# One store in ten goes out as 120 lines and 8 lines: a float32 cross-attention kernel with all its transfers on one queue

## The chip, the cores and the metric

The kernel runs on one core of a Trainium2 chip. The metric is the device time of one launch in microseconds (us), lower is better. All inputs lie in HBM when the launch begins, and the output lies in HBM when it ends.

## The reference, cut to what matters

```python
# x: (64, 512, 512) float32, ctx_1024: (64, 77, 512) float32
scores = jnp.einsum('brd,bfd->brf', x, ctx_1024)
weights = jax.nn.softmax(scores, axis=-1)
context = jnp.einsum('brf,bfd->brd', weights, ctx_1024)
return x + context
```

For each of 64 batches, 512 rows attend to 77 keys, and the result is added to the rows. Nothing is scaled and nothing is shared between batches.

## The kernel before, in words

**Data.** The host lays x and the context of a batch side by side, transposed, as `xcT[batch]`: 128 partitions (called lines here) of 2368 float32, 9472 bytes each. Of a line 8192 bytes are x and the rest is the context. One load brings a whole batch into one of ten SBUF slots, `xc_sb0` to `xc_sb9` (batch b lies in slot b mod 10). The result is added in place into the x part of the slot (`x_sb`), and one store writes it back to `outT[batch]`: 128 lines of 8192 bytes.

**Work of a batch.** TensorE (PE) makes the scores (`score`, L263, 64 small matmuls), transposes the context (`turn_ctx`, L273) and the probabilities (`turn_probs`, L283), and makes the weighted sum (`attend`, L296, 8 matmuls). VectorE (DVE) finds the maxima, splits operands into a high and a low part, and adds the weighted sum to x (`add`, L377, four chunks a batch, which count up `chunk_added`). ScalarE (ACT) makes the exponentials and copies out of PSUM. GpSimd (POOL) normalises and rearranges the context.

**Order.** All engines walk the same steps. In step t, PE scores batch t, transposes for t-1 and attends for t-2. The first 3 steps (SP: 13) stand alone, the rest lies in a hardware loop unrolled by ten, and SP has ten more steps and a tail after its loop.

**Transfers.** SP issues every DMA, on one hardware queue. In step t it waits for the four added chunks of batch t-2 and issues its store (L177). Then it issues the load of batch t+5 (L156), which goes into the slot that batch t-5 has used, so SP first waits on `stored[slot]` until the store of batch t-5 has landed. That store was issued three steps earlier. A semaphore such as `stored[s]` or `x_loaded[s]` counts 16 for a landed DMA. Batches 0 to 9 are loaded at once at the start, batch 0 in five pieces (L159, L162). Batches 62 and 63 are stored in four pieces each as their chunks are added (`store_by_chunk`, L168).

Of the kernel before, what the change touches and what calls it, by code (L numbers as in the profile page):

```python
# [41 lines left out]
P = 128  # L42
UNROLL = 10
# [3 lines left out]
DMA = 16  # L47
WARM = 12
KEYS = 77
LINE = 64  # L50


class Batch:
# [10 lines left out]

def cross_attention(nc, xcT, outT):
    B, _, T, C, _ = outT.shape
    K, W = KEYS, xcT.shape[2]
    R = T * P
# [9 lines left out]
    with ExitStack() as stack:  # L78
# [6 lines left out]
        def semaphore(name):  # L85
            return stack.enter_context(nc.semaphore(name))
# [3 lines left out]
        x_sb = [slot[:, 0:T * R].rearrange("p (t c r) -> p t c r", t=T, c=C) for slot in xc_sb]  # L90
# [22 lines left out]
        stored = [semaphore(f"stored{s}") for s in range(UNROLL)]  # L113
# [26 lines left out]
        def steps(engine, step, end, peel=PEEL, rounds=ROUNDS):  # L140

            for t in range(peel):
                step(0, t)
            with engine.Fori(0, rounds) as i:
                for u in range(UNROLL):
                    step(i, peel + u)
            for t in range(peel + rounds * UNROLL, end):
                step(0, t)

        block = stack.enter_context(nc.Block())  # L150

        @block.sync
        def _(sp):
            def load(b):
                if b.offset > 0:
                    sp.dma_start(xc_sb[b.slot][:], xcT[b.index]).then_inc(x_loaded[b.slot], DMA)  # L156
                    return

                sp.dma_start(xc_sb[0][:, T * R:W], xcT[0, :, T * R:W]).then_inc(first_ctx_loaded, DMA)  # L159
                for t in range(T):  # L160
                    rows = slice(t * R, t * R + R)
                    sp.dma_start(xc_sb[0][:, rows], xcT[0, :, rows]).then_inc(first_loaded[t] if t else x_loaded[0], DMA)  # L162

            def store_by_chunk(b):

                for c in range(C):
                    sp.wait_ge(chunk_added, b.index * C + c + 1)
                    sp.dma_start(outT[b.index, :, :, c], x_sb[b.slot][:, :, c]).then_inc(stored[b.slot], DMA)  # L168

            def step(i, t):  # L170
                if t >= B:
                    store_by_chunk(Batch(i, t - 2))
                elif t >= 2:
                    b = Batch(i, t - 2)

                    sp.wait_ge(chunk_added, b.index * C + C)
                    sp.dma_start(outT[b.index], x_sb[b.slot][:]).then_inc(stored[b.slot], DMA)  # L177
                if UNROLL <= t + AHEAD < B:
                    b = Batch(i, t + AHEAD)

                    sp.wait_ge(stored[b.slot], b.round * DMA)
                    load(b)

            for t in range(UNROLL):
                load(Batch(0, t))

            steps(sp, step, peel=PEEL + UNROLL, rounds=ROUNDS - 2, end=B + 2)

            for s in range(UNROLL):
                by_chunk = s in ((B - 2) % UNROLL, (B - 1) % UNROLL)  # L190
                stores = len(range(s, B, UNROLL)) + (C - 1 if by_chunk else 0)
                sp.wait_ge(stored[s], stores * DMA)

        @block.gpsimd
        def _(pool):
# [276 lines left out]
```

## Time and profile before

| | |
|---|---|
| three runs | 368.07, 368.25, 365.75 us; median 368.07 us |
| the profiled execution's own time | 367.38 us |
| its span, first to last instruction | 365.5 us |
| mean granted TensorE clock | 0.989 of full speed |
| busy share: PE, DVE, ACT, POOL | 94%, 76%, 73%, 32% |
| moved by DMA | 144.91 MB, 396 GB/s over the span |
| share of the 16 DMA engines' time taken by the packets of SP's queue | 95.7% |

The profiled execution lies 0.7 us under the median and its span 1.9 us under its own time. PE and the DMA engines are both near full. An average over the span can't tell which of them sets the time in which stretch.

### The profile page before, as it was taken

Reading aid. Unit: us, or ns where it says so; the run is one execution under the profiler, and the core shown is the slowest. Engines: PE = TensorE matmul, PEld = TensorE weight load, DVE = VectorE, ACT = ScalarE, POOL = GpSimd, SP = SyncE. Lnnn points to the kernel's source line nnn. Section 1 sums busy time; section 2 is a strip of 40 time slices with the busy share of each in tenths; the row PEclk is TensorE's granted clock in tenths of the full one; section 3 lists DMA queues with packets and bytes.
Section 4 is the critical chain, followed back from the end, with each engine's and each line's share of the span. In section 5 each row is a group of like instructions: output and inputs, shape, how many; then the busy total and the mean of one; then the engine's idle time right before and its main releaser. Section 6 shows DMA issues by size and latency. Waiting matters only on the chain.

```text
span 365.5 us, 13706 instructions
## 1 busy us (share of the span) xinstructions
PE 342.9 (94%) x5132; PEld 296.2 (81%) x5132; DVE 277.5 (76%) x519; ACT 267.7 (73%) x833; POOL 116.6 (32%) x262
## 2 busy tenths in 40 slices
PE   8799999999999999999999999999999999999953
PEld 6688888888888888888888878778787787887842
DVE  2388888888888888888888787777877878778655
ACT  1787778777887788778877776876867768668650
POOL 1332333323332333233323323323233133232310
PEclk9999999999999999999999999999999999999987
DMA  7999999999999999999999999999999999995547
GB/s 259 425 426 418 421 420 423 426 425 428 426 428 425 428 426 427 428 427 427 427 429 425 424 429 425 426 428 425 426 426 420 410 410 400 402 400 212 238 158 206
DMA packets 22959, 144.91 MB, mean 396 GB/s; under 512 B 2208, under 2 KB 6432, under 8 KB 6944
## 3 DMA queue, kind: packets, MB, share of 16 engines
q1 hardware_dynamic: 22944, 144.71, 95.7%
q8 instruction: 9, 0.15, 0.2%
q14 instruction: 6, 0.05, 0.0%
HBM read 77.59 MB, written 67.11 MB: 396 GB/s over the span
## 4 chain that ended last, share of the span: by engine, by line
PE 52%; DMA 39%; ACT 3%; issue 3%; DVE 1%; SPq 1%; ACTq 0%
PE scores L263 23%; DMA xc_sb<-xcT 23%; PE context L296 18%; DMA outT<-xc_sb 16%; PE pT_ps L283 6%; PE ctx_ps L273 4%; ACT exps L349 2%; DVE xc_sb L377 1%; ACT pT L319 1%; SPq L162 0%; DVE pT L382 0%; SPq L177 0%; SPq L159 0%; DVE inv_sum L410 0%; SPq L156 0%
## 5 line engine op out<-in xcount | busy, mean ns | idle before, releaser
L319 ACT ACTIVATE pT<-pT_ps 96x512 fp32r<-96x512 f32 (+2 forms) x192 | 113.3, 590 | 78.4 <-PE pT_ps L283 76.1
L377 DVE TENSOR_TENSOR xc_sb<-context,xc_sb 128x512 f32<-128x512 f32 x256 | 164.9, 685 | 0.6 <-PE context L296 0.3
L263 PE MATMUL scores<-xc_sb 128*64 128x77 f32 x4096 | 152.3, 231 | 10.6 <-DMA xc_sb<-xcT 10.6
L263 PEld LDWEIGHTS scores<-xc_sb 128*64 128x64 f32 x4096 | 142.3, 136 | 23.5 <-DMA xc_sb<-xcT 16.9
L220 POOL TENSOR_TENSOR probs<-exps,inv_sum 128x308 f32<-128x308 f32 (+1 forms) x128 | 73.4, 596 | 232.1 <-DVE inv_sum L410 136.2
L296 PE MATMUL context<-pT,ctx 128*128 128x512 f32 x512 | 137.4, 411 | 5.0 <-issue 2.7
L296 PEld LDWEIGHTS context<-pT,ctx 128*128 128x128 f32 x512 | 93.5, 193 | 22.7 <-issue 5.4
L349 ACT ACTIVATE exps<-scores,neg_max 128x77 f32<-128x77 f32 x256 | 78.1, 317 | 7.3 <-DVE neg_max L402 7.3
L402 DVE TENSOR_REDUCE neg_max<-scores 128x4 f32<-128x308 f32 x64 | 30.6, 478 | 68.4 <-PE scores L263 68.4
L319 ACT ACTIVATE ctx<-ctx_ps 128x512 fp32r<-128x512 f32 (+1 forms) x128 | 75.6, 591 | 2.3
L349 ACT ACTIVATION_READ_ACCUMULATOR exps<-scores,neg_max 128x1 f32 x256 | 51.4, 201 | 0.0
L382 DVE TENSOR_TENSOR pT<-pT_ps,pT 77x512 fp32r<-77x512 f32 x64 | 43.4, 678 | 6.1 <-ACT pT L319 6.1
L382 DVE TENSOR_TENSOR ctx<-ctx_ps,ctx 77x512 fp32r<-77x512 f32 x64 | 43.3, 677 | 0.1
L283 PE MATMUL pT_ps<-identity,probs 128*128 128x128 f32 x256 | 41.9, 286 | 0.3 <-DVE pT L382 0.3
L273 PEld LDWEIGHTS ctx_ps<-identity,ctx_cols 128*128 128x128 f32 x256 | 31.8, 140 | 9.4 <-issue 0.9
L273 PE MATMUL ctx_ps<-identity,ctx_cols 128*128 128x128 f32 x256 | 38.7, 273 | 0.7 <-DVE ctx L382 0.7
L283 PEld LDWEIGHTS pT_ps<-identity,probs 128*128 128x128 f32 x256 | 26.9, 141 | 6.1 <-issue 0.4
L205 POOL COPY ctx_cols<-xc_sb 128x308 f32<-128x308 f32 x64 | 28.4, 444 | 1.6 <-DMA xc_sb<-xcT 1.6
L206 POOL COPY ctx_cols<-xc_sb 128x180 f32<-128x180 f32 x64 | 21.6, 337 | 0.0
L410 DVE RECIPROCAL inv_sum<-row_sum 128x4 f32<-128x4 f32 x64 | 11.4, 178 | 7.6 <-ACT exps L349 2.7
L245 PE MATMUL context<-ones 128*128 128x512 f32 x12 | 5.0, 595 | 1.5 <-DVE ones L368 1.5
L245 PEld LDWEIGHTS context<-ones 128*128 128x128 f32 x12 | 3.7, 315 | 2.4 <-DVE ones L368 1.5
(11 smaller groups left out, 3.9 us busy)
## 6 DMA issues: line engine op xcount, KB each, us to landing
xc_sb<-xcT SPq DMA_DIRECT2D x63, 1184.0 KB, 18.0
outT<-xc_sb SPq DMA_DIRECT2D x62, 1024.0 KB, 15.4
outT<-xc_sb SPq DMA_DIRECT2D x8, 256.0 KB, 3.2
xc_sb<-xcT SPq DMA_DIRECT2D x4, 256.0 KB, 4.5
xc_sb<-xcT SPq DMA_DIRECT2D x1, 160.0 KB, 2.3
```

The source lines that it names most:

```text
L205: nc.gpsimd.tensor_copy(cols[:, :, 0:K], source[:])
L206: nc.gpsimd.tensor_copy(cols[:, :, K:K + Z], source[:, :, Q:K]).then_inc(ctx_cols_ready, 1)
L220: last = nc.gpsimd.tensor_tensor(probs[b.parity][:, :, cols], source, scale.to_broadcast(list(source.shape)), ALU.mult)
L263: last = nc.tensor.matmul(tiles(scores[b.parity])[h, t, :], x_sb[b.slot][:, t, c, h], ctxT_sb[b.slot][:, c, :], start=(c == 0), stop=(c == ...
L273: last = nc.tensor.transpose(ctx_ps[:, c * P:(c + 1) * P], ctx_cols[b.parity][:, c, :], identity[:])
L283: last = nc.tensor.transpose(pT_ps[:, t * P:(t + 1) * P], probs[b.parity][:, t, :], identity[:])
L296: last = nc.tensor.matmul(context[c][:], ctx[b.parity][n][:, c * P:(c + 1) * P], pT[b.parity][n][:], start=(n == 0), stop=(n == 1))
L319: return nc.scalar.activation(out, in_, ACT.Copy)
L349: last = nc.scalar.activation(exps[s][:, r, :], tiles(scores[s])[:, r, :], ACT.Exp, bias=neg_max[s][:, r:r + 1], accum_out=row_sum[s][:, r ...
L377: nc.vector.tensor_tensor(x, context[c][:].rearrange("p (t r) -> p t r", t=T), x, ALU.add).then_inc(chunk_added, 1)
L382: return nc.vector.tensor_tensor(out, value, high.bitcast(F32), ALU.subtract)
L402: nc.vector.tensor_reduce(neg_max[b.parity][:], tiles(scores[b.parity]), AX.X, ALU.max, negate=True).then_inc(neg_max_ready, 1)
```

## The change

The store of a batch that lies in slot 5 is cut by lines: lines 0 to 119 go out as one DMA, and lines 120 to 127 as a second one right behind it. Both count up `stored[5]`, so whoever waits for that slot waits for 32 a round where it was 16. Batches 5, 15, 25, 35, 45 and 55 lie in slot 5 and are stored whole, so six stores of the 62 whole ones are cut. Bytes, order, loads and all compute are the same.

```diff
+SPLIT = 5
+BULK = 120
...
+        def stores_of(slot):
+            return 2 if slot == SPLIT else 1
...
+            def store(b):
+                out, x = outT[b.index], x_sb[b.slot]
+                for lines in (slice(0, BULK), slice(BULK, P)) if b.slot == SPLIT else (slice(0, P),):
+                    sp.dma_start(out[lines], x[lines]).then_inc(stored[b.slot], DMA)
...
-                    sp.dma_start(outT[b.index], x_sb[b.slot][:]).then_inc(stored[b.slot], DMA)
+                    store(b)
...
-                    sp.wait_ge(stored[b.slot], b.round * DMA)
+                    sp.wait_ge(stored[b.slot], b.round * stores_of(b.slot) * DMA)
...
-                stores = len(range(s, B, UNROLL)) + (C - 1 if by_chunk else 0)
-                sp.wait_ge(stored[s], stores * DMA)
+                whole = len(range(s, B, UNROLL)) - by_chunk
+                sp.wait_ge(stored[s], (whole * stores_of(s) + by_chunk * C) * DMA)
```

SP's queue inside its loop, before, where the store of slot 5 stands between the loads into slots 1 and 2. A row ISA is a wait or a register step, `outT<-xc_sb` is a store, `xc_sb<-xcT` a load, and 128x2048 are the lines and the float32 of each:

```order
40 L177 DMA outT<-xc_sb 128x2048
41 L156 ISA [waits stored1]
42 L156 DMA xc_sb<-xcT 128x2368
43 L176 ISA
44 L177 ISA [waits chunk_added]
45 L177 DMA outT<-xc_sb 128x2048
46 L156 ISA [waits stored2]
47 L156 DMA xc_sb<-xcT 128x2368
```

The same place of SP's queue after:

```order
42 L161 ISA [waits stored1]
43 L161 DMA xc_sb<-xcT 128x2368
44 L186 ISA
45 L172 ISA [waits chunk_added]
46 L172 DMA outT<-xc_sb 120x2048
47 L172 ISA
48 L172 DMA outT<-xc_sb 8x2048
49 L161 ISA [waits stored2]
50 L161 DMA xc_sb<-xcT 128x2368
```

One DMA and one register step come in ahead of the next load's wait. The same stands once ahead of the loop (batch 5) and once behind it (batch 55). On the other engines no instruction moves.

## Rows read from the trace of the kernel before

**Rows 1.** The page: TensorE's line, and the span in 40 equal slices.
```profile
PE 342.9 (94%) x5132; PEld 296.2 (81%) x5132; DVE 277.5 (76%) x519; ACT 267.7 (73%) x833; POOL 116.6 (32%) x262
...
PEclk9999999999999999999999999999999999999987
DMA  7999999999999999999999999999999999995547
```

**Rows 2.** Stretches: length, busy us (x count) of five engines, PEclk, DMA share, GB/s.
```profile
100.00:140.00 40.00, 40.00 (x602) 34.76 (x598) 33.09 (x62) 31.79 (x103) 13.05 (x29) 1.00 1.01 426
...
205.00:250.00 45.00, 42.04 (x642) 36.31 (x641) 34.45 (x65) 33.30 (x104) 14.48 (x32) 1.00 1.01 426
250.00:300.00 50.00, 46.46 (x714) 40.06 (x715) 38.19 (x71) 37.46 (x117) 16.30 (x36) 1.00 1.01 419
300.00:323.00 23.00, 21.53 (x330) 18.54 (x327) 17.40 (x33) 16.65 (x52) 7.24 (x16) 1.00 1.01 405
```

**Rows 3.** The chain that ended last, in order of time: start us, us, what.
```profile
20.34 2.31 PE scores L263 x64
...
181.33 2.31 PE scores L263 x64
188.19 19.22 DMA xc_sb<-xcT
207.45 2.38 PE scores L263 x64
...
342.96 2.38 PE scores L263 x64
```

**Rows 4.** What SP waited for, 100 to 140 us and then 205 to 323 us.
```profile
SPq L177 <- DVE xc_sb L377: 27.5, 7, 4.1
...
SPq L177 <- DVE xc_sb L377: 60.9, 21, 3.1
SPq L156 <- DMA outT<-xc_sb: 34.0, 20, 1.9
```

**Rows 5.** The stores: all issues, then issue to landing 100 to 140, 205 to 323.
```profile
L177 SPq DMA_DIRECT2D outT<-xc_sb x62: 332/338/353, 21.3 to 352.2; - x62
...
DMA to landing us min/median/max: 10.9/12.8/13.9
...
DMA to landing us min/median/max: 18.7/19.0/19.1
```

**Rows 6.** The page: packets, queues, and the DMAs issued.
```profile
DMA packets 22959, 144.91 MB, mean 396 GB/s; under 512 B 2208, under 2 KB 6432, under 8 KB 6944
...
q8 instruction: 9, 0.15, 0.2%
...
xc_sb<-xcT SPq DMA_DIRECT2D x63, 1184.0 KB, 18.0
outT<-xc_sb SPq DMA_DIRECT2D x62, 1024.0 KB, 15.4
outT<-xc_sb SPq DMA_DIRECT2D x8, 256.0 KB, 3.2
xc_sb<-xcT SPq DMA_DIRECT2D x4, 256.0 KB, 4.5
xc_sb<-xcT SPq DMA_DIRECT2D x1, 160.0 KB, 2.3
```

**Rows 7.** The DMA engines, 337.5 to 338.8 us, 40 slices of 0.0325 us.
```profile
GB/s 0 0 0 0 0 0 0 0 252 0 0 0 0 0 0 0 0 0 0 252 0 0 0 0 0 0 0 0 0 0 252 0 0 0 0 0 0 0 0 0
DMA packets 3, 0.02 MB, mean 19 GB/s; under 512 B 0, under 2 KB 0, under 8 KB 0
```

**Rows 8.** The DMA engines, 326 to 343 us, 40 slices of 0.425 us.
```profile
DMA  8999999999412111597997800000009979970100
GB/s 348 408 411 414 416 433 395 433 458 395 183 80 96 58 77 77 212 463 311 523 389 311 334 22 22 19 39 19 19 19 424 504 311 485 427 311 22 45 19 19
```

**Rows 9.** TensorE in order of time, from 342.96 us, with the idle time before.
```profile
342.96 2.38 PE L263 MATMUL scores<-xc_sb 128*64 128x77 f32 x64 [0.36 <-DMA xc_sb<-xcT]
...
350.51 3.65 PE L296 MATMUL context<-pT,ctx 128*128 128x512 f32 x8 [2.31 <-DVE xc_sb L377]
...
357.25 3.65 PE L296 MATMUL context<-pT,ctx 128*128 128x512 f32 x8 [2.65 <-issue]
```

## The prediction

> **What bounds the kernel now.** I read the page first, and it leaves two candidates: PE is busy 94% of the span and the DMA engines are at 9 in nearly every slice [rows 1]. An average can't choose, so next comes the chain that ended last, in order of time. Up to 181 us it is PE alone: the scores of one batch start at 20.34 us, those of another at 181.33 us, and 31 steps of 5.193 us lie between [rows 3]. At 188 us the chain jumps to a load that takes 19.22 us to land, and from there on it goes from load to store to load. The last scores, of batch 63, start at 342.96 us, the ones at 207.45 us are those of batch 39, so a step now takes 135.51 / 24 = 5.646 us. That is 0.45 us over what PE needs. The kernel has two stages, PE's and then DMA's.
>
> Is DMA's stage limited by bandwidth? A batch moves 128 x (9472 + 8192) bytes = 2.261 MB. At the 426 GB/s of the full stretches [rows 2] that is 5.31 us a step, not 5.65. At 5.65 us it is 400 GB/s, and the rate does fall to 405 [rows 2]. So late in the run some engines stand still part of the time while SP waits 1.7 us a step (34.0 us in 20 waits) for a store to land [rows 4]. Those stores take 19.0 us to land where they took 12.8 us early on, when no load waited for one [rows 4, 5].
>
> Engines that idle while a transfer is late mean that the work is uneven among them. The end of the stage shows how. By 330.3 us the rate collapses from about 400 to under 100 GB/s, and yet the load of batch 63, issued earlier, is not in until 342.96 us [rows 3, 8]. In the quiet stretch of 337.5 to 338.8 us exactly three packets of 8 KB start, 11 slices apart, which is 0.358 us: one engine of the sixteen, alone, working off what the fifteen others have long finished [rows 7]. The kernel waits for **one slow engine**. Full-rate engines need 8192 bytes / (426 / 16 GB/s) = 0.308 us for such a packet.
>
> How the lines are dealt can be counted. There are 63 + 62 + 8 + 4 + 1 = 138 DMAs and 2208 packets under 512 bytes, which is 16 a DMA: an end mark of each engine [rows 6]. So each DMA of 128 lines gives 8 lines to each of 16 engines. The slow one gets as many as any. Over a step its 141,312 bytes take 5.646 us, 25.0 GB/s where the others reach 26.6.
>
> **The change, part by part.**
>
> (1) The 120 lines. At 8 lines an engine they fill fifteen engines and leave one with nothing. The left-out engine is spared 8 packets of 8 KB in each of six stores. If it is the slow one, a packet is worth between 0.308 us (full rate) and 0.358 us [rows 7]; six stores spare it 6 x 8 x 0.308 = 14.8 to 17.2 us. All six come before the load of batch 63 in the queue.
>
> (2) The 8 lines. The likeliest dealing is one line to each of eight engines: 6 x 0.308 = 1.8 us more for those by the end. The bound on the other side is all eight lines on one engine, 14.8 us for it; the bound below is nothing, if they fall to engines with time to spare. I take 1.8 us, since every DMA in the trace is dealt as widely as its lines allow.
>
> (3) SP. One more issue of 0.338 us [rows 5] in six steps, 2 us in all, and behind it stands the load of the batch five steps ahead. While loads are asked for that early, 0.34 us is no loss: in 100 to 140 us SP waits 3.9 us a step for DVE's adds [rows 4]. With that cover gone (a load that is late anyway) it would cost 0.34 us at each of the last splits, under 1 us.
>
> (4) The wait for slot 5 asks for both pieces. The second is queued right behind the first and lands with it or 0.3 us later; behind that wait stand one load and the stores after it. Nothing, by the same cover.
>
> What is late next? Spared 14.8 to 17.2 us, the slow engine has no need of more than 11.0 us (below), so at least 3.8 us, more than one split store's worth, may be wasted on early splits, when it isn't behind much. The fifteen others: 64 loads of 1.212 MB and the 57 stores ahead of the last load make 137.4 MB, at 426 GB/s 322.5 us; with 2 us of start and 1.8 us from (2) they have batch 63 in at 326 us. Compute: PE at its 5.193 us a step starts the scores of batch 63 at 181.33 + 29 x 5.193 = **331.93 us**. So PE ends last, and by 5.6 us over the fifteen. That it can keep 5.193 us under full DMA load is what it does from 20 to 181 us.
>
> The gain is 342.96 - 331.93 = 11.0 us. What follows batch 63's scores, 365.5 - 342.96 = 22.5 us, is compute with gaps of its own and the chunk stores, and I leave it as it is. The clock could give something back there: it is 1.00 in every stretch of rows 2, and in the tail eight matmuls take 3.65 us [rows 9], about twice what they take on the chain at full clock; that is 1.2 GHz for 2.4, after PE had stood idle 2.3 and 2.65 us. These gaps remain, so I keep the 3.65 us; the low end holds 3.6 us in case both recover.
>
> Sum: the profiled execution's 367.38 - 11.0 = 356.4 us; against the median of 368.07 us, 357.0 us. That is the forecast.
>
> **Which engine is left out** decides it, and the rows can't name engines. What they say is that the slow one is one and the same over the whole stage and gets the same 8 lines as the others. I hold that the cut-off end of the dealing order, the engine of lines 120 to 127, is likelier to be the odd one than any in the middle, and give it three chances in four; that is a judgement and the weakest link.
>
> On this the Trainium skill speaks. "DMA: Bandwidth & Descriptors", in "Why a DMA increments its semaphore by 16 and not by 1", says that a DMA runs on the largest number of engines up to 16 that divides its line count, and on this kind of queue on the lowest-numbered ones: 15 engines for 120 lines and the first eight for 8. The 16 end marks a DMA agree for 128 lines; no 120 is in this trace. The same page, "Latency and other measured facts", has engines 7 and 15 as usually slower than the others. By 15 the change would give the 357.0 us above. By 7 it would give the 370 us of the first rival.
>
> **The rivals.**
>
> (a) *The slow engine is one that gets the eight lines.* Nothing is taken from it and six lines are added, 6 x 0.308 to 0.358 = 1.8 to 2.1 us, all on the path, since its backlog is what SP and PE wait for in the whole second stage: 368.07 + 2.0 = 370.1 us, slower than before. For it: nothing in the rows tells one engine from another. It passes 1% (3.7 us) only if the slow engine gets two lines or more of the eight; with all eight it is 15 to 17 us, 384 us. Chance 0.12 for one line, 0.03 for more.
>
> (b) *Neither part touches the slow engine's share*: it sits among the seven that get 8 of the 120 lines and none of the 8, or the 120 lines are dealt differently than I think. 368 us. Chance 0.05.
>
> (c) *Relieved, but something else holds.* The load of a step waits for the store of three steps before, 3 x 5.19 = 15.6 us. Store latency was at 12.8 us in 100 to 140 us [rows 5] and the fifteen engines' own 5.31 us a step is still 0.12 us over PE's. If their queue fills too, the steps after 181 us take 5.31 + 0.03 us: batch 63 at 181.33 + 29 x 5.34 = 336.2 us, 361.3 us in all. It would also come out so if the early splits are wasted. Chance 0.06.
>
> (d) *The slow engine is late because it fetches code.* The instruction queue takes 0.2% of sixteen engines' 365.5 us, 11.7 us in all [rows 6], the size of the loss, and if one engine does all of it the change relieves or misses it just the same. It only alters why, not how much, and has no chance of its own.
>
> **How the numbers follow.** 357.0 us has 0.74, (c) 0.06, (a) 0.12 and 0.03, (b) 0.05. The range reaches from the forecast with the clock's 3.6 us, 353.4, to (c) with some 2 us for the bounds of (2) and (3), 364.0; that holds 0.80. Faster by over 1%, which is about what a measurement of this kernel can tell from none, 0.79; slower by over 1% 0.03; the rest, 0.18.
>
> **What the profile after would show.** PE's scores 5.19 us apart to the end; no wait of L161 for a store in 205 to 323 us, or nearly none; store latency staying under 15.6 us; 426 GB/s up to some 325 us and then a fall without a lone engine behind it; end marks of 15 and 8 for the two pieces, so that packets under 512 bytes go from 2208 to 2208 + 6 x (15 + 8 - 16) = 2250. If (a), the same picture as before with the last scores at 345 us. What would make me wrong is above all the identity of the engine; next, a store of 120 lines that is dealt on fewer than fifteen engines.

## The result, and the profile after

The change makes the kernel slower: 372.82 us (372.47 to 373.21, 4 runs) against 367.73 us (365.75 to 368.25, 4 runs), a ratio of 1.0157 with a 95% interval of 1.0129 to 1.0184. The forecast was 357.0 us with a range of 353.4 to 364.0, and it had the kernel faster, not slower. The profiled execution took 372.47 us, with a span of 370.7 us.

The page after: packets and queue (against [rows 6]).

```profile
DMA packets 23001, 144.91 MB, mean 391 GB/s; under 512 B 2250, under 2 KB 6474, under 8 KB 6986
...
outT<-xc_sb SPq DMA_DIRECT2D x6, 960.0 KB
...
outT<-xc_sb SPq DMA_DIRECT2D x6, 64.0 KB
```

There are 2250 packets under 512 bytes, 42 more than before, which is 6 x (15 + 8 - 16). So the lines are dealt as the prediction had it: 120 lines on fifteen engines, 8 lines on eight. Two kernels further down count each part by itself: the 120 lines alone give 2202 such packets (6 x (15 - 16) from 2208), the 8 lines alone 2256 (6 x 8).

The chain that ended last, after: start us, us, what (against [rows 3]).

```profile
165.98 2.31 PE scores L273 x64
172.31 17.83 DMA outT<-xc_sb
190.30 19.63 DMA xc_sb<-xcT
209.97 2.38 PE scores L273 x64
...
255.56 2.38 PE scores L273 x64
...
302.66 2.38 PE scores L273 x64
308.92 19.10 DMA outT<-xc_sb
328.04 20.05 DMA xc_sb<-xcT
348.13 2.38 PE scores L273 x64
```

The picture is that of before. The chain leaves PE three steps earlier (its last scores ahead of the DMA stage start at 165.98 us in place of 181.33), and the last scores start at 348.13 us where they started at 342.96. That is 5.17 us, the whole of the loss; the 22.5 us behind them are unchanged. The engine that the kernel waits for was not relieved.

The loss isn't spread evenly. The scores at 209.97, 255.56, 302.66 and 348.13 us are those of batches 39, 47, 55 and 63, which before start at 207.45, 252.69, 297.89 and 342.96 us (the first and the last in [rows 3]):

```profile
252.69 2.38 PE scores L263 x64
...
297.89 2.38 PE scores L263 x64
```

So they are 2.52, 2.87, 4.77 and 5.17 us late. In the queue the first three split stores lie ahead of the load of batch 39, and one more lies in each interval behind it. The fourth costs 0.35 us, the fifth 1.90 and the sixth 0.40.

What SP waited for, 205 to 323 us, after (against [rows 4]).

```profile
SPq L172 <- DVE xc_sb L387: 56.6, 20, 3.1
SPq L161 <- DMA outT<-xc_sb: 37.6, 21, 3.1
```

The loads still wait for stores, 37.6 us in 21 waits. A new thing shows in the rate. These are the stretches in which the first and the fifth split store are issued (at 47.5 and 262.0 us), with the columns of [rows 2]; first before, then after.

```profile
45.00:62.00 17.00, 17.00 (x252) 14.67 (x252) 14.28 (x28) 13.88 (x46) 5.71 (x13) 1.00 1.01 422
...
261.00:275.00 14.00, 13.10 (x175) 11.03 (x173) 11.23 (x22) 10.66 (x36) 3.62 (x8) 1.00 1.01 425
```

```profile
45.00:62.00 17.00, 17.00 (x249) 14.68 (x247) 14.27 (x28) 13.90 (x48) 5.49 (x13) 1.00 1.00 403
...
261.00:275.00 14.00, 11.55 (x190) 10.10 (x192) 10.01 (x19) 10.11 (x29) 4.54 (x10) 1.00 0.98 357
```

The engines are as busy as before (share 1.00 and 0.98) and move 5 and 16% less. Busy at a lower rate means that packets take longer, and a fall of 16% is on many engines, as one of sixteen at a full stop would take off 6%. Not every split store shows it: around the second and the fourth (100 to 114 and 205 to 219 us) the rate is 424 and 420 GB/s, where it was 426 and 428. The prediction had nothing of the kind.

### The profile page after: what moved, and what is told of

It is laid out like the page before. It is cut to its first block, busy times and chain, and to the rows that moved or that the text cites. A ratio compares the mean times of both kernels' runs of the same rounds, so it can differ in the third digit from the quotient of the medians.

```text
span 370.7 us, 13724 instructions
## 1 busy us (share of the span) xinstructions
PE 344.0 (93%) x5132; PEld 296.4 (80%) x5132; DVE 277.5 (75%) x519; ACT 268.1 (72%) x833; POOL 116.8 (32%) x262
## 2 busy tenths in 40 slices
DMA packets 23001, 144.91 MB, mean 391 GB/s; under 512 B 2250, under 2 KB 6474, under 8 KB 6986
## 4 chain that ended last, share of the span: by engine, by line
PE 49%; DMA 42%; ACT 3%; issue 3%; DVE 2%; POOL 0%; SPq 0%; ACTq 0%; POOLq 0%
PE scores L273 21%; DMA xc_sb<-xcT 21%; DMA outT<-xc_sb 21%; PE context L306 17%; PE pT_ps L293 6%; PE ctx_ps L283 3%; ACT exps L359 2%; PE context L255 1%; DVE xc_sb L387 1%; ACT pT L329 1%; POOL probs L230 0%; DVE pT L392 0%; SPq L172 0%; DVE inv_sum L420 0%; DVE ones L378 0%
```

## The experiments

Two questions stood: which engine is the slow one, and what slows the packets of a split store. The kernel before ran beside each group, at 367.0 to 367.4 us, and the record has the five groups on five different chips, so what is slow is not a fault of one chip. Where an edit is to `store`, only the lines that differ are shown; the counts that the waits ask for follow. Kernels that leave lines out or store them twice are for measuring only.

### One part of the change at a time

**e1_only120**: 120 lines, no second DMA.

```diff
-                for lines in (slice(0, BULK), slice(BULK, P)) if b.slot == SPLIT else (slice(0, P),):
-                    sp.dma_start(out[lines], x[lines]).then_inc(stored[b.slot], DMA)
+                lines = slice(0, BULK) if b.slot == SPLIT else slice(0, P)
+                sp.dma_start(outT[b.index][lines], x_sb[b.slot][lines]).then_inc(stored[b.slot], DMA)
```

> The six split stores issue their 120 lines and leave the last 8 lines out (those lines of batches 5, 15, ... 55 are not written). Engine load: fifteen engines as before, the sixteenth 48 packets less, and no engine gets a ninth line. Theory A (the slow engine is one of the low eight and the whole loss of 5 us is its ninth line in six stores): the time of before, 367.7 us, within 1 us. Theory B (the ninth line costs 2.0 us and the other 3.2 us come from the way 120 lines are dealt, 8 neighbouring lines an engine, so that engines read through each other's SBUF ports and every packet of that store is slow): 3.2 us over before, about 371 us. The forecast's theory (the engine left out is the slow one) would give 357 us; I give it next to nothing now.

370.97 us (369.25 to 372.39), ratio 1.011 (1.0066 to 1.0155): 3.6 us over before (2.4 to 5.7 by the interval), though no engine carries more and one carries less. Storing 120 lines on fifteen engines costs by itself. The four runs scatter, and the kept trace is of the fastest, 369.25 us.

**e2_extra8**: whole stores, and 8 lines once more behind the six.

```diff
+                sp.dma_start(outT[b.index], x_sb[b.slot][:]).then_inc(stored[b.slot], DMA)
+                if b.slot == SPLIT:
+                    sp.dma_start(spare[b.slot, 0:EXTRA], x_sb[b.slot][P - EXTRA:P]).then_inc(stored[b.slot], DMA)
```

> All stores go out whole. Behind each of the six stores of slot 5 the last 8 lines are stored a second time, into a spare buffer in HBM: the second DMA, its issue, its end marks and the ninth line on eight engines, without the 120-line dealing. Theory A: all of the loss, 372.8 us. Theory B: 6 x 0.31 to 0.36 us = 1.9 to 2.2 us over before, 369.7 us. If the slow engine is not among those that get the eight lines: 367.7 us.

369.91 us (368.47 to 370.2), ratio 1.0059 (1.0039 to 1.0079): 2.2 to 2.5 us, the ninth line of theory B. The two parts add up to some 6 us; the change costs 5.1.

**e3_split64**: `BULK = 64`.

> The split stores go out as 64 and 64 lines: 4 lines for each of 16 engines in both, no ninth line. Theory A: 367.7 us, within 1 us. Theory B, port conflicts: the first 64 lines reach only half of the SBUF ports, so each half store would be slowed most of all, up to twice its time, 2.45 us a split store; 3 to 15 us over before, 371 to 382 us. If any second DMA costs something by itself, this and the next kernel show the same small loss.

371.14 us (370.57 to 373.25), ratio 1.0113 (1.0069 to 1.0156): 3.7 us, without a ninth line. It doesn't yet tell ports from a price of the second DMA. In its kept trace the scores that start at 331.26 us took 4.00 us in place of 2.38, in a stretch (330 to 336 us) with a granted clock of 0.72, so a part of it is TensorE's.

**e4_halves**: two DMAs of 128 half lines.

```diff
+                for tiles in (slice(0, T // 2), slice(T // 2, T)) if b.slot == SPLIT else (slice(0, T),):
+                    sp.dma_start(out[:, tiles], x[:, tiles]).then_inc(stored[b.slot], DMA)
```

> The split stores go out as two DMAs of 128 lines with half of each line (4096 bytes): the second DMA and twice the packets, with the load and the ports of a whole store. Theories A and B both: 367.7 us, within 1 us (48 more packets and 6 more end marks an engine, under 0.3 us). A loss of 3 us or more here would mean that it is the second DMA as such that costs.

369.34 us (368.46 to 370.62), ratio 1.0065 (1.0042 to 1.0088). A miss of both theories: 1.9 to 2.4 us where none was expected. The next group explains most of it.

### Which engine is slow, and what a packet costs it

**e5_every8, e6_every7, e9_every4, e10_every2, e11_every5** are e2_extra8 without its condition and with `EXTRA` = 8, 7, 4, 2, 5: one line more behind each whole store, on as many of the lowest engines.

> Behind every whole store (62 of them) the last 8 lines are stored again into a spare buffer: the ninth line of the change, ten times as often, on eight engines. If the slow engine is among the eight: its step goes from 5.65 to 5.65 + 0.33 = 5.98 us and the kernel to about 367.4 + 60 x 0.33 = 387 us. If it is not, the eight get 5.31 + 0.31 = 5.62 us a step, still under the slow one's, and the time stays at 368 to 370 us.

> The same with the last 7 lines, so that seven engines get a line more. If the slow engine is among these seven too: the time of the kernel with 8 lines, 387 us by the ninth-line theory. If it is exactly the eighth engine, the one dropped between the two kernels: 368 to 371 us.

> Behind every whole store its last 4 lines are stored again into a spare buffer, one line on each of the four lowest engines. With 7 and with 8 lines the step of the last stage was 5.97 us. If the slow engine is among the lowest four: 5.97 us and 388.5 us again. If it is one of the next three: step 5.65 us, 367 to 370 us, and then stores dealt to four engines or fewer could relieve it.

> The same with 2 lines, on the two lowest engines. 388.5 us if the slow engine is the first or the second, 367 to 370 us if it is a higher one.

> The same with 5 lines, on the five lowest engines: together with the two kernels beside it it tells the fifth engine (slow here, not with 4) from the sixth and seventh (not slow here). 388.5 or 367 to 370 us.

| lines | time, us | runs | last two scores of the chain | step |
|---|---|---|---|---|
| 2 | 368.13 | 8 | 300.24, 345.00 | 5.60 |
| 4 | 372.48 | 2 | 303.85, 348.76 | 5.61 |
| 5 | 388.52 | 2 | 317.00, 364.75 | 5.97 |
| 7 | 388.56 | 2 | 316.55, 364.35 | 5.98 |
| 8 | 388.45 | 2 | 316.48, 364.27 | 5.97 |

Eight batches lie between two such scores. The chain with 4 lines and then with 5:

```profile
212.76 2.38 PE scores L273 x64
...
303.85 2.38 PE scores L273 x64
310.49 18.45 DMA spare<-xc_sb
328.96 19.76 DMA xc_sb<-xcT
348.76 2.38 PE scores L273 x64
```

```profile
317.00 2.38 PE scores L273 x64
323.64 20.36 DMA spare<-xc_sb
344.01 20.70 DMA xc_sb<-xcT
364.75 2.38 PE scores L273 x64
```

Between 4 and 5 lines the step jumps by 0.36 us, and 7 or 8 engines add nothing more. The end marks show that n lines use n engines (2332, 2456, 2518, 2642 and 2704 packets under 512 bytes for 2, 4, 5, 7 and 8 lines, 62 x n over 2208). If they are always the first n, **the slow engine is the fifth of the sixteen.** Its extra line costs (388.45 - 367.32) / 62 = 0.34 us. With 2 lines, 62 second DMAs cost 0.7 us together (0.2 to 2.6 by the interval), so a second DMA as such is nearly free.

With 4 lines the time rises 5.1 us, a miss of both expected times, although the step doesn't rise. The kept trace shows when: batch 39's scores start at 212.76 us, 5.3 us late, and batch 63's at 348.76, 5.8 us late. So the last 24 steps cost 0.5 us in all, and the loss is an early one. Two events go with it: batch 1's scores took 4.00 us in place of 2.38 (the granted clock was 0.83 from 10 to 20 us), and from 40 to 50 us the DMA engines moved 353 GB/s where they moved 425. Why the rate fell there is open.

The Trainium skill ("DMA: Bandwidth & Descriptors", "Latency and other measured facts") has engines 7 and 15 as usually slower. The runs here don't agree: it is neither the last nor the eighth. The same row takes the likely cause to be one of DMAs issued from GpSimd, and this kernel's are all issued from SP, so it may not be meant for this case. The Trainium skill's rule on the number of engines ("DMA: Bandwidth & Descriptors", "Why a DMA increments its semaphore by 16 and not by 1"), the lowest-numbered ones on this kind of queue, agrees with the end marks and with the five kernels.

**e7_halves_all**: e4_halves for every whole store.

> Every whole store goes out as two DMAs of 128 half lines, where the kernel with six of them was 2 us slower. If the second DMA as such costs 0.3 to 0.4 us: 62 x 0.35 = 22 us more, 389 us. If the 2 us were a shift of when SP's waits begin that happens once, not a price for each: 367 to 371 us.

383.34 us (382.6 to 384.08): 16.0 us more, 0.26 us a store, and a step of (359.87 - 312.99) / 8 = 5.86 us. The same bytes in nine more packets (8 and an end mark) cost 0.21 us of step, 0.024 us each. That explains most of e4's 2 us, 6 x 0.26 = 1.6 us. The time lies between the two that were expected.

### What the 120 lines cost

**e8_only120_all**: `lines = slice(0, BULK)`. **e12_only120_half**: `if b.slot % 2` in place of `if b.slot == SPLIT`.

> Every whole store writes only its first 120 lines on fifteen engines (the last 8 lines of batches 0 to 61 are not written). One engine gets no store packets at all and none gets more than 8. If dealing 120 lines costs 0.5 us a store by ports shared between engines: 62 x 0.5 = 31 us or more over before, 398 us or more. If the cost is in the change from one dealing to the other, six times in the kernel before this one, it happens once: 368 us.

> The stores of the five odd slots write only 120 lines (31 whole stores; their last 8 lines are not written), the others 128. Six such stores had cost 3.6 us and 62 of them 1.6 us. If each change of dealing between one store and the next costs 0.3 to 0.5 us: there are 60 changes here where there were 12, so 18 us or more over before, 385 us. If it is paid once, when the engines first fall out of step: 1 to 4 us over before, 368.5 to 371.5 us.

62 such stores: 368.92 us (368.48 to 369.63), 1.6 us over before. 31: 373.22 us (372.23 to 374.21), 5.8 us. Six: 3.6 us. It is no fixed price for a store and none for each change from one dealing to the other, and 5.8 us is also more than was expected of a price that is paid once. With 31, batch 39's scores start at 211.92 us and batch 63's at 347.54, so 4.47 of its 4.58 us are lost ahead of batch 39 and next to nothing behind it:

```profile
211.92 2.38 PE scores L272 x64
...
347.54 2.38 PE scores L272 x64
```

The case with 62 also shows something about the slow engine: its last scores come 344.35 - 299.18 = 8 x 5.646 us apart, as slow as before, so it is not the one engine that such a store leaves out. Whether it then carries other lines than in a store of 128, no run shows.

**e13_mid64, e14_low64**: e1_only120 with `slice(32, 96)` and with `slice(0, 64)`.

> The six stores of slot 5 write only lines 32 to 95 (the other 64 lines of those batches are not written): 4 lines for each of 16 engines instead of 8. The slow engine is spared 24 packets, 24 x 0.34 = 8.2 us. If the extra cost of odd dealings comes from engines that read through one SBUF port at the same time: none here, since 64 such lines reach all sixteen ports, 359 us. If any store that is not 128 lines costs 0.5 us: 362 us.

> The same with lines 0 to 63 (lines 64 to 127 of those batches are not written). The same packets on each engine, but by the port theory two engines at each of eight ports: 0.3 to 1.2 us a store slower than with lines 32 to 95, 2 to 7 us in all, 361 to 366 us. If ports play no part: the same time as with lines 32 to 95, within 1 us.

356.28 us (355.72 to 357.64), ratio 0.9723 (0.9692 to 0.9755), and 358.89 us (356.95 to 360.29), ratio 0.9776 (0.9728 to 0.9824). Twenty-four packets less on each engine, the slow one among them, are worth 10.7 us. That is 2.5 us more than 24 x 0.34, and 2.7 us under the lower expected time; where these come from is open. The first kernel's chain from 274.67 us:

```profile
274.67 2.31 PE scores L272 x64
279.87 2.31 PE scores L272 x64
286.05 16.39 DMA outT<-xc_sb
302.46 19.73 DMA xc_sb<-xcT
322.24 2.38 PE scores L272 x64
```

and PE behind it, with the last scores:

```profile
332.60 2.38 PE L272 MATMUL scores<-xc_sb 128*64 128x77 f32 x64
...
340.15 2.43 PE L305 MATMUL context<-pT,ctx 128*128 128x512 f32 x8 [2.28 <-DVE xc_sb L386]
```

PE keeps its 5.193 us nearly to the end, and batch 63's scores start at 332.60 us; the prediction had 331.93 for a kernel relieved of its slow engine. Since PE holds this one, it hides part of the difference to its twin. The two intervals overlap, and the twin is neither within 1 us of this one nor in the 361 to 366 us of the port theory. So the same pair was run with lines added.

**e17_copy_mid64, e18_copy_low64**: e2_extra8 with lines 32 to 95, and with 0 to 63.

```diff
-                    sp.dma_start(spare[b.slot, 0:EXTRA], x_sb[b.slot][P - EXTRA:P]).then_inc(stored[b.slot], DMA)
+                    sp.dma_start(spare[b.slot, 32:96], x_sb[b.slot][32:96]).then_inc(stored[b.slot], DMA)
```

> All stores whole; behind each of the six of slot 5 its lines 32 to 95 are stored once more into a spare buffer: 4 lines more for each of 16 engines, which by the port theory reach all sixteen ports. 6 x 4 x 0.34 = 8.2 us more than before for the slow engine: 375.2 us by both theories.

> The same with lines 0 to 63, which reach eight ports, two engines at each. Port theory: 2 to 7 us over the kernel with lines 32 to 95, 377 to 382 us. If ports play no part: the same as that kernel within 1 us.

375.67 us (374.75 to 376.6), ratio 1.0231 (1.0207 to 1.0256), against 380.5 us (376.63 to 381.86), ratio 1.0342 (1.0295 to 1.0389). The first is what 24 packets at 0.34 us give. The second moves the same bytes in packets of the same size from other lines and takes 4.8 us more, with intervals that lie apart. The same stretches of time as above, first with lines 32 to 95, then with 0 to 63 (the fifth copies are issued at 264.6 and 269.4 us):

```profile
45.00:62.00 17.00, 17.00 (x249) 14.76 (x248) 14.26 (x28) 13.90 (x49) 5.45 (x12) 1.00 1.01 417
...
261.00:275.00 14.00, 12.80 (x178) 10.76 (x178) 11.22 (x22) 10.99 (x37) 3.74 (x9) 1.00 1.01 427
```

```profile
45.00:62.00 17.00, 17.00 (x263) 14.73 (x263) 14.27 (x28) 13.89 (x45) 6.07 (x13) 1.00 1.01 404
...
261.00:275.00 14.00, 12.83 (x198) 10.96 (x198) 11.26 (x22) 10.99 (x36) 4.58 (x10) 1.00 1.02 380
```

Full engines, 404 and 380 GB/s in place of 417 and 427: the picture that the change's first and fifth split stores gave. At equal load, engines are slower with one choice of lines than with the other. The places in HBM that are written change with the lines, and no run keeps them apart.

**When the 4.8 us are lost.** The scores of batches 39, 47, 55 and 63, first with lines 32 to 95, then with 0 to 63:

```profile
211.31 2.38 PE scores L272 x64
...
257.80 2.38 PE scores L272 x64
...
304.33 2.38 PE scores L272 x64
...
351.69 2.38 PE scores L272 x64
```

```profile
216.16 2.38 PE scores L272 x64
...
262.63 2.38 PE scores L272 x64
...
309.27 2.38 PE scores L272 x64
...
356.68 2.38 PE scores L272 x64
```

The second kernel is 4.85 us behind the first at batch 39 and 4.99 us at batch 63. So in these two executions the whole difference comes with the first three copies, and the last three cost the same in both, although the rate falls in the second kernel there too (380 against 427 GB/s). A low rate of many engines is thus not by itself a loss of time: behind batch 39 the kernel waits for the slow engine, and by the prediction's figures the others have 5.65 - 5.31 = 0.34 us a step to spare. That this is why the late copies cost no more was not tested.

The Trainium skill gives a layout that would do this ("SBUF — State Buffer", "Door 1: The DMA port swizzle"): lines whose numbers differ by 32 inside one half of SBUF share a port. By it lines 32 to 95 reach sixteen ports, and lines 0 to 63 reach eight. The sign of both pairs agrees (356.28 against 358.89 us, 375.67 against 380.5 us).

### Taking lines from the slow engine

**e15_relief12** with slots 0 and 5, **e16_relief19** with slots 1, 5 and 8.

```diff
+                cuts = (0, BULK, 116, 120, 124, P) if b.slot in RELIEF else (0, P)
+                for low, high in zip(cuts, cuts[1:]):
+                    sp.dma_start(out[low:high], x[low:high]).then_inc(stored[b.slot], DMA)
```

> Stores of slots 0 and 5 (13 stores) go out as 112 lines on sixteen engines, 7 each, and four DMAs of 4 lines each on the four lowest engines. Complete output. The fifth engine has 7 lines in place of 8 in twelve stores ahead of the last load: 12 x 0.34 = 4.1 us less, 363.3 us, if the odd dealing of 112 lines costs nothing. If it costs 0.3 to 0.5 us a store like that of 120 lines: 0 to 2 us over before, 367 to 369 us.

> The same for slots 1, 5 and 8 (19 stores, of which 18 are ahead of the last load). The fifth engine: 18 x 0.34 = 6.1 us less; the four lowest get three lines more in each, 16.5 us, and come to the slow engine's level. 361.5 us if the dealing costs nothing, 367 us or more if it does or if the four lowest become the bound.

381.5 us (380.38 to 384.75) and, widely scattered, 384.45 to 390.97 us, ratios 1.0428 (1.0375 to 1.0481) and 1.0554 (1.046 to 1.0647). The relief comes out as a loss of 14.5 us and of 17 to 24 us, far outside what was expected. The first one's stretch from 250 to 300 us:

```profile
250.00:300.00 50.00, 44.78 (x671) 39.12 (x666) 34.90 (x66) 33.35 (x104) 14.90 (x34) 0.97 0.99 382
```

The DMA engines are at 0.99 and move 382 GB/s where it was 419 [rows 2]. Storing 112 lines and four pieces costs more here than the line saved. How much of it is the 112 lines and how much the three lines more on the four lowest was not separated.

## Why the prediction was wrong

**What bounds the kernel: right.** Two stages, a single slow engine behind the second, and 11 us to be had without it: a kernel with 24 packets fewer on every engine took 356.28 us, its last scores 0.7 us from the worked-out start. That it relieves all sixteen alike leaves the 11 us as fitting, not as shown for the one engine.

**The step that failed first: which engine is left out.** I gave three chances in four to the engine of lines 120 to 127, on no row, and called it the weakest link. It is the fifth. The change takes nothing from it and gives it one line in each of six stores, so rival (a) happened, to which I had given 0.12 for one line. With sixteen engines equally likely the left-out one would have had 1 chance in 16 and rival (a) 8 in 16, and the rows held nothing to set against that. The prediction did name the engine's identity as what would make it wrong before all else.

**The term that was mis-sized: rival (a)'s 2.0 us for a loss of 5.1.** Its own line was sized well: 0.308 to 0.358 us forecast, 0.34 measured, 2.0 us for six. What was missing is a price in part (1), where I counted the 120 lines as eight packets an engine at the usual rate. They cost 3.6 us alone (2.4 to 5.7 by the interval). In the kept trace of the change the price is uneven: past the 0.34 us of a ninth line, the fourth and the sixth split store cost next to nothing, the fifth some 1.5 us and the first three some 1.5 us together. I had looked only at how many packets an engine gets, and not at how fast they go.

**Part (2), one line on each of eight engines: right.** The 2250 end marks and the flat 5.97 us with 5, 7 and 8 lines bear it out.

**Part (3), SP, and part (4), the wait: right.** 62 second DMAs of 2 lines cost 0.7 us in all.

**The spare time of the other engines** holds: with one more line a store on the four lowest, the step of the last stage stays at 5.61 us. The 5.1 us that this kernel lost came early, and not from that stage.

**Rival (d)**, code fetching as the cause of the slowness, doesn't fit: the step is 5.65 us from 207.45 to 342.96 us, and of the instruction queue's nine packets eight start in the first 100 us, one behind 343 us, and none between.

**Still open.** What a store of 120 lines costs and why: 3.1 of the change's 5.1 us hang on it, and 31 such stores cost 5.8 us, but 62 only 1.6 us. It could be that engines which meet at a port in every store drift apart once and then stay apart. That would go with losses that lie ahead of batch 39 for the most part, but it was argued, not shown. That ports are shared as described was not seen directly; what is shown is that the choice of lines, with the HBM places that go with it, is worth 4.8 us for six copies. And why the fifth engine is slow is unknown.

## What to carry to other kernels

Where DMA is full, look for the engine that is last, not at the mean: fifteen engines at rest and a rate of one packet at a time just ahead of a late landing show it. Before moving lines off it, find out which one it is, with one extra line on the lowest n engines behind every store; the n at which the step jumps is its number. Go by the step and not by the time: with 4 lines the time rose 5.1 us here and the step not at all. And keep whole 128-line transfers: stores of 120 lines, and of 64 and 64, cost 3.6 to 3.7 us for six here, without a line added to the slow engine.

## What the runs showed of the hardware

- One of sixteen DMA engines, the fifth, needed 5.65 us a batch where the full rate of 426 GB/s gives 5.31. It was found with 4 and 5 lines on one chip, and 7 and 8 lines gave the same step on another.
- DMAs of 2, 4, 5, 7 and 8 lines use that many engines, and 120 lines fifteen. A line more on two or four of them left the step at 5.60 and 5.61 us, on five, seven or eight it is 5.97.
- Six copies of 64 lines out of SBUF took 4.8 us more as lines 0 to 63 than as lines 32 to 95. In the two kept traces 4.85 us of this lie ahead of batch 39.
- The times scatter more with lines 0 to 63, 376.63 to 381.86 us, than with lines 32 to 95, 374.75 to 376.6.
